# Attention scores of a GNN layer: one product over three bf16 parts side by side, joined on VectorE

## The chip, the cores and the metric

The kernel runs as one program on 1 core of a Trainium2 chip. The metric is the device time in microseconds (us). The core's engines run their own instruction streams and meet at semaphores: TensorE (PE; PEld for its weight loads), VectorE (DVE), ScalarE (ACT), GpSimd (POOL) and SyncE (SP). VectorE, ScalarE and TensorE exchange data in SBUF and in the eight PSUM banks `ps0` to `ps7`.

## What is computed

Four graph layers follow one another over 3125 nodes and 50000 edges (graph attention, two graph convolutions, a convolution with edge attributes, an interaction network). The change lies in the first, the graph attention:

```python
h = (x @ W).reshape(n, NHEAD, OUT_FEATS)
h_l = (a_l * h).sum(-1)
h_r = (a_r * h).sum(-1)
e = h_l[row] + h_r[col]
e = jnp.where(e > 0, e, ALPHA * e)
m = jax.ops.segment_max(e, row, num_segments=n)
ex = jnp.exp(e - m[row])
denom = jax.ops.segment_sum(ex, row, num_segments=n)
att = ex / (denom[row] + 1e-16)
msg = att[:, :, None] * h[col]
out = jax.ops.segment_sum(msg, row, num_segments=n)
```

There are four heads of 64 features. `row` is the edge's source and `col` its destination node here.

## The kernel before

The nodes stand in 25 tiles of 125 rows. The edges are sorted on the device into units of 2 x 128 slots (G = 2), each unit belonging to one tile of nodes. There are 220 units (UNITS), and each edge stage is a software pipeline of turns: in turn v an engine does step k for unit v - k. The first 128 turns are written out (AHEAD; 136 on TensorE), and the rest run in a loop of eight turns a lap (OHS), whose start reads eight tile numbers at once (L396, a TENSOR_LOAD).

For the attention stage the table HMB holds, for each node, eight values: h_l of the four heads and the maximum of the four heads. They are kept as three bf16 parts whose sum is the fp32 value; `split` makes them once ahead of the stage, all first parts of all tiles, then all second, then all third (L1400). The steps of a turn v are:

- VectorE (`attention`, L1428): accumulate the scatter product of unit v - 6 into ACC (L1286); e = h_l + h_r of unit v - 3 (L1443), where h_l is read from PSUM and h_r from the gathered rows `gat`; the one-hot `ohb` of unit v (L1365); the leaky slope (L1448); the first half of the weighing of unit v - 4 by its probabilities (L1453); e minus the maximum, read from PSUM again, which raises `scores` (L1462); the second half of the weighing (L1453).
- ScalarE (`attend`, L897 on): copy the transposed one-hot from PSUM to `ohT` (L901); the exponential of unit v - 3 when `scores` allows (L905); the one-hot of unit v - 4 as fp32, `ohw` (L909); in turns 4 to 127 a share of the degree sums (L917 five times in four turns of each six, L922 in the fifth); the DMA that brings unit v back into `gat` (L927).
- TensorE (`attention`, L1852): the scores products of unit v - 2 (L1860): for each half g three products that add in PSUM, one for each bf16 part, into `ps2` or `ps3`, after waiting for `ohT_ready` and for `scores` of the unit that used that bank before; the transposes of the one-hot of unit v - 1 (L1849); the scatter products of unit v - 5 (L1816), which need `ohw` (`ohw_ready`) and the weighed messages (`msgs`); in every sixth turn of the first part twenty degree products (L1826).

VectorE makes the tile masks for the degree sums in every sixth of those turns (L1407, L1410). GpSimd writes edge records by indirect DMA beside all this (L713).

Every turn of an engine is in program order: an instruction that waits for a semaphore holds those behind it.

## Time and profile before

| | |
|---|---|
| Time, median of 3 runs | 5561.68 us (5557.15 to 5566.94) |
| Time of the profiled execution | 5553.95 us |
| Its span, first to last instruction | 5552.2 us |
| Mean granted TensorE clock | 0.855 |
| Attention stage, first to last scores product | 959.7 to 1493.0 us |
| Scores products L1860 | 1320 |

A row of the profile names the line of the kernel, the engine, the operation, and what it writes and reads. A clock of 1 is 2.4 GHz and 0.5 is 1.2 GHz; these are the two levels. "issue" as the releaser means that the engine waited for nothing that the profile shows.

### The profile page before, as it was taken

The page shows a single profiled execution, that of the slowest core. Times are in us where ns is not written, and L with a number is a line of the kernel's source. Part 1 is how long each engine was busy: PE and PEld are TensorE (multiplying, and loading weights), DVE is VectorE, ACT ScalarE, POOL GpSimd, SP SyncE. Part 2 cuts the span into 40 slices and gives each one's busy share as a digit, 9 for nine tenths or more (in the row PEclk, how much of TensorE's full clock was granted, in tenths as well). Part 3 has the DMA queues.
Part 4 walks back from the last instruction along what each step waited for, and adds up shares of the span by engine and source line. Part 5 has one row for each costly group of instructions (what it writes and reads, how often), then busy time and mean ns, then how long its engine had stood idle before and what let it go on. Part 6 is the DMA issues. An engine that isn't in the chain of part 4 may idle for free.

```text
span 5552.2 us, 100946 instructions
## 1 busy us (share of the span) xinstructions
PE 4083.8 (74%) x20544; PEld 2844.1 (51%) x20545; DVE 3798.6 (68%) x12562; ACT 2442.2 (44%) x7085; POOL 3552.1 (64%) x3691
## 2 busy tenths in 40 slices
PE   4776666888766666777777777777787777877777
PEld 2335555655545454444444446555565555655555
DVE  8998876777765555333566656777766777667776
ACT  1139887784432222000111112555565555655555
POOL 3777767777457775777567771577725777257772
PEclk6786666778878888666699998999999999999999
DMA  6037756666946664333245541466625666256662
GB/s 217 22 90 214 208 180 184 154 158 169 145 133 184 183 184 125 104 105 105 84 116 131 131 131 45 128 183 181 182 76 146 183 182 180 74 152 182 182 181 72
DMA packets 625440, 802.76 MB, mean 145 GB/s; under 512 B 306447, under 2 KB 461320, under 8 KB 625285
## 3 DMA queue, kind: packets, MB, share of 16 engines
q0 software_dynamic: 166784, 419.68, 26.7%
q1 hardware_dynamic: 393708, 294.33, 18.3%
q10 hardware_dynamic: 64792, 87.10, 5.6%
q8 instruction: 46, 0.75, 0.1%
q14 instruction: 110, 0.89, 0.0%
HBM read 637.90 MB, written 161.27 MB: 144 GB/s over the span
## 4 chain that ended last, share of the span: by engine, by line
DVE 24%; issue 20%; POOL 18%; PE 15%; DMA 10%; ACT 6%; DVEq 5%; ACTq 0%; SPq 0%; POOLq 0%
POOL gat L736 18%; DMA gat<-rows,DIDX 6%; DVE msg L1687 6%; PE ps L1762 6%; DVE small L1679 6%; PE ps L1816 5%; DVEq L396 4%; ACT small L975 3%; PE ps L1752 2%; DMA gat<-rows_h,SIDX 2%; DVE wide L1375 1%; PE ps L1860 1%; DVE KEEP L1256 1%; DVE KEEP L1257 1%; DVE KEEP L1259 1%
## 5 line engine op out<-in xcount | busy, mean ns | idle before, releaser
L736 POOL DMA_INDIRECT gat<-rows,DIDX x2640 | 2526.7, 957 | 1444.4 <-issue 712.1
L1286 DVE TENSOR_TENSOR ACC<-ps,ACC 125x256 f32 (+2 forms) x1540 | 635.5, 413 | 847.1 <-PE ps L1816 597.0
L1816 PE MATMUL ps<-msg,ohw 128*125 128x258 f32 (+1 forms) x3520 | 1005.2, 410 | 9.4 <-ACT ohw L965 9.1
L1816 PE MATMUL ps<-gat,oh 128*125 128x256 f32 x1760 | 719.6, 550 | 362.1 <-DMA gat<-rows,DIDX 259.7
L1816 PEld LDWEIGHTS ps<-gat,oh 128*125 128x125 f32 x1760 | 420.6, 265 | 585.0 <-issue 314.2
L1816 PEld LDWEIGHTS ps<-msg,ohw 128*125 128x125 f32 x3520 | 637.9, 201 | 92.3 <-ACT ohw L965 12.8
L1958 PE MATMUL ps<-BT,DH 125*128 x1320 | 367.1, 278 | 404.7 <-DVE msg L1687 279.8
L888 ACT ACTIVATE msg<-oh,gat 128x125 f32<-128x125 f32 x1760 | 522.1, 385 | 223.0 <-DMA gat<-rows_h,SIDX 174.3
L965 ACT ACTIVATE ohw<-DH,small 128x125 f32<-128x125 bf16 x1320 | 454.6, 392 | 336.0 <-DVE small L1674 332.7
L971 ACT ACTIVATE msg<-msg 128x512 f32<-128x512 f32 x660 | 415.7, 630 | 376.8 <-DVE msg L1687 376.8
L1836 PE MATMUL ps<-IDENT,msg 128*125 128x128 f32 x1760 | 394.4, 394 | 199.9 <-ACT msg L888 118.5
L736 POOL DMA_INDIRECT gat<-rows_h,SIDX x440 | 417.7, 949 | 178.5 <-issue 104.3
L1679 DVE BATCH_NORM_STATS2 small<-msg 128x6 f32<-128x256 f32 x1320 | 494.1, 416 | 2.1 <-ACT msg L971 2.1
L713 POOL DMA_INDIRECT by_dst<-BT x400 | 403.4, 1009 | 138.8 <-issue 122.0
L1958 PEld LDWEIGHTS ps<-BT,DH 125*128 125x128 bf16 x1320 | 129.0, 98 | 675.9 <-issue 667.6
L1836 PEld LDWEIGHTS ps<-IDENT,msg 128*125 128x125 f32 x1760 | 339.6, 288 | 254.7 <-ACT msg L888 176.0
L1687 DVE TENSOR_TENSOR msg<-ps,gat 128x512 f32<-128x512 f32 x660 | 444.8, 674 | 12.9 <-DMA gat<-rows,DIDX 10.2
L1274 DVE TENSOR_SCALAR oh<-IOTA,DH 128x125 f32<-128x125 f32 x1320 | 374.8, 343 | 0.1
L1959 PE MATMUL ps<-BT,DH 125*128 x1320 | 365.5, 277 | 0.0
L1961 PE MATMUL ps<-SH,DH 96*128 96x256 bf16 x1320 | 363.2, 275 | 0.0
L1960 PE MATMUL ps<-KEEP,DH 125*128 x1320 | 360.7, 273 | 0.0
L1816 PE MATMUL ps<-msg,oh 128*125 128x256 f32 x880 | 247.3, 404 | 147.7 <-DVE msg L1582 73.8
(299 smaller groups left out, 6755.7 us busy)
## 6 DMA issues: line engine op xcount, KB each, us to landing
DH<-turned_of SPq DMA_DIRECT2D x660, 192.0 KB, 2.7
spill<-gat SPq DMA_DIRECT2D x220, 260.0 KB, 3.0
gat<-spill ACTq DMA_DIRECT2D x220, 260.0 KB
gat<-rows,DIDX POOLq DMA_INDIRECT x2640
turned_of<-msg SPq DMA_DIRECT2D x220, 192.0 KB, 2.1
by_dst<-msg SPq DMA_DIRECT2D x20, 792.0 KB, 16.8
ohT<-by_dst SPq DMA_DIRECT2D x220, 64.0 KB, 2.2
BT<-in_edge_attr SPq DMA_DIRECT2D x50, 250.0 KB
```

What stands on the lines that cost most here:

```text
L713: pool.indirect_dma_start(to_dst, bass.IndirectOffsetOnAxis(ap=lanes_of["dst"][:, k:k + 1], axis=0), lanes_record[:, r, j, :], None).then_ ...
L736: pool.indirect_dma_start(gat[:, r, g, 0:width], None, table, bass.IndirectOffsetOnAxis(ap=index[:, v * G + g:v * G + g + 1], axis=0)).the ...
L888: ins = act.activation(cand[:, r % 2, h, g, :], oh[:, r, g, 0:P], ACT.Identity, bias=gat[:, r, g, D + h:D + h + 1], scale=-BIG)
L965: ins = act.activation(ohw[:, o % 2, g, :], tring[:, k, g * 128:g * 128 + P], ACT.Copy, scale=small[:, 8 + o * 2 + g:9 + o * 2 + g])
L971: act.activation(msg[:, o, :, 0:D], msg[:, o, :, 0:D], ACT.Relu).then_inc(msg_relu, 1)
L1274: ins = dve.tensor_scalar(dest[:, r, g, 0:P], (IOTAB if dest is ohb else IOTA)[:, 0:P], head_[:, bass.ds(col, 1)], None if scale is None e ...
L1286: dve.tensor_tensor(A[:, bass.ds(t * aw, width)], psum[6 + r % 2][0:P, 0:width], A[:, bass.ds(t * aw, width)], ALU.add).then_inc(acc_done, 1)
L1679: ins = dve.bn_stats(small[:, 16 + g * 6:22 + g * 6], msg[:, o, g, 0:D])
L1687: dve.tensor_tensor(msg[:, o, :, 0:D], psum[2 + o % 2][:, :].rearrange("p (g f) -> p g f", g=G), gat[:, o, :, 0:D], ALU.add).then_inc(msgs, 1)
L1816: ins = pe.matmul(psum[6 + r % 2][0:P, 0:width], lhs(g), rhs(g), start=(g == 0), stop=(g == G - 1))
L1836: ins = pe.transpose(psum[2 + 2 * (r % 2) + h // 2][0:P, (h % 2) * 256 + g * 128:(h % 2) * 256 + g * 128 + 128], cand[:, r % 2, h, g, :], ...
L1958: pe.matmul(place, own_T, BTB[0:P, bass.ds(t * 2 * D, D)], start=True, stop=False)
```

## The change

The three bf16 parts of one tile now stand side by side in HMB: 24 columns a tile, 8 for each part. TensorE makes one product of 24 columns per half instead of three of 8 that add in PSUM. VectorE adds the three parts with a `tensor_reduce` from PSUM into 16 columns of `small`. From there it makes e and, later, e minus the maximum, so PSUM is read once. TensorE's wait ahead of the scores products is for the new semaphore `parts_joined` instead of `scores`. `parts_joined` is raised after the reduce. Since there is one link more in VectorE's chain of small operations, each of them moves one place back in the turn: e behind the one-hot, the leak behind the first half of the weighing, the scores behind the second half. In the edge stage later on, only a counter's start changes (`UNITS * 4`).

```diff
-            parts = HMB.rearrange("p (k n) -> p k n", k=3)
-            link(split(link, HM[:, :], [parts[:, k, :] for k in range(3)], wide[:, 0, 0:T * 2 * HEADS]))
+            parts = HMB.rearrange("p (t k c) -> p t k c", k=3, c=2 * HEADS)
+            link(split(link, hm, [parts[:, :, k, :] for k in range(3)],
+                       wide[:, 0, 0:T * 2 * HEADS].rearrange("p (t c) -> p t c", t=T)))
...
-                    cu.at(UNITS + (v - 3) * 2)
-                    hs = psum[2 + o % 2][:, 0:G * 8].rearrange("p (g c) -> p g c", g=G)
+                    cu.at(UNITS + (v - 3) * 3)
+                    hs = small[:, 32 + (o % 2) * 16:48 + (o % 2) * 16].rearrange("p (g c) -> p g c", g=G)
                     e = small[:, o * 8:o * 8 + 8].rearrange("p (g h) -> p g h", g=G)
-                    summed = cu.mark(dve.tensor_tensor(e, hs[:, :, 0:HEADS], gat[:, o, :, D:AW], ALU.add))
+                    joined = cu.mark(dve.tensor_reduce(
+                        hs, psum[2 + o % 2][:, 0:G * 24].rearrange("p (g k c) -> p g c k", g=G, k=3), AX_X, ALU.add))
                 if on(0):
                     hot_pair(ohb[:, r, :, :], psum[4][:, 0:P], v, ALU.is_equal).then_inc(oh_ready, 1)
                 if on(3):
-                    cu.await_(summed)
-                    leaked = cu.mark(dve.scalar_tensor_tensor(e, e, ALPHA, e, ALU.mult, ALU.max))
+                    cu.await_(joined)
+                    dve.sem_inc(parts_joined, 1)
+                    summed = cu.mark(dve.tensor_tensor(e, hs[:, :, 0:HEADS], gat[:, o, :, D:AW], ALU.add))
...
                 if on(3):
+                    cu.await_(summed)
+                    leaked = cu.mark(dve.scalar_tensor_tensor(e, e, ALPHA, e, ALU.mult, ALU.max))
+                if on(4):
+                    weigh(1).then_inc(msgs, 1)
+                if on(3):
                     cu.await_(leaked)
                     dve.tensor_tensor(e, e, hs[:, :, HEADS:], ALU.subtract).then_inc(scores, 1)
-                if on(4):
-                    weigh(1).then_inc(msgs, 1)
...
-                    wait_past(pe, scores, v - 3)
+                    wait_past(pe, parts_joined, v - 3)
                     for g in range(G):
-                        for k in range(3):
-                            ins = pe.matmul(psum[2 + o % 2][:, g * 8:g * 8 + 8], ohbT[0:P, o, g * 128:(g + 1) * 128],
-                                            HMB[:, bass.ds(k * T * 8 + t * 8, 8)], start=(k == 0), stop=(k == 2))
+                        ins = pe.matmul(psum[2 + o % 2][:, g * 24:g * 24 + 24], ohbT[0:P, o, g * 128:(g + 1) * 128],
+                                            HMB[:, bass.ds(t * 24, 24)], start=True, stop=True)
```

VectorE, one turn of the written-out part, before. `msg` is the weighed messages, `small` the scores, `chain_u` the semaphore by which VectorE waits for its own small operations:

```order
L1286 ISA [waits acc_done,part_ready]
L1286 TENSOR_TENSOR ACC<-ps6,ACC 125x260
L1443 TENSOR_TENSOR small<-ps3,gat 128x8 [waits reloaded3,mid_ready]
L1365 TENSOR_TENSOR oh<-ps4,SH 128x250
L1448 SCALAR_TENSOR_TENSOR small<-small 128x8 [waits chain_u]
L1453 TENSOR_TENSOR msg<-gat,msg 128x256 [waits probs]
L1462 TENSOR_TENSOR small<-small,ps3 128x8 [waits chain_u]
L1453 TENSOR_TENSOR msg<-gat,msg 128x256
```

The same turn now:

```order
L1287 ISA [waits acc_done,part_ready]
L1287 TENSOR_TENSOR ACC<-ps6,ACC 125x260
L1445 TENSOR_REDUCE small<-ps3 128x16 [waits reloaded3,mid_ready]
L1366 TENSOR_TENSOR oh<-ps4,SH 128x250
L1452 TENSOR_TENSOR small<-small,gat 128x8 [waits chain_u]
L1457 TENSOR_TENSOR msg<-gat,msg 128x256 [waits probs]
L1466 SCALAR_TENSOR_TENSOR small<-small 128x8 [waits chain_u]
L1457 TENSOR_TENSOR msg<-gat,msg 128x256
L1471 TENSOR_TENSOR small<-small 128x8 [waits chain_u]
```

A reduce stands where e was made. The scores are the last operation of the turn instead of the last but one.

TensorE, one turn, before (`staged` holds HMB; an ISA row computes an address):

```order
L1860 ISA [waits scores]
L1860 MATMUL ps2<-staged,ohT 128x8
L1860 ISA
L1860 MATMUL ps2<-staged,ohT 128x8
L1860 ISA
L1860 MATMUL ps2<-staged,ohT 128x8 x4
L1849 MATMUL ps1<-IDENTB,oh 125x128 [waits ohT_ready,oh_ready]
L1849 MATMUL ps1<-IDENTB,oh 125x128
L1816 MATMUL ps7<-msg,ohw 125x260 [waits acc_done,msgs,ohw_ready]
L1816 MATMUL ps7<-msg,ohw 125x260
```

The same turn now:

```order
L1866 ISA [waits parts_joined]
L1866 MATMUL ps3<-staged,ohT 128x24 x2
L1856 MATMUL ps0<-IDENTB,oh 125x128 [waits ohT_ready,oh_ready]
L1856 MATMUL ps0<-IDENTB,oh 125x128
L1823 MATMUL ps6<-msg,ohw 125x260 [waits acc_done,msgs,ohw_ready]
L1823 MATMUL ps6<-msg,ohw 125x260
```

Four products and two address computations are gone, and the wait ahead of them has another name. The transposes and the scatter products, with their waits, stand as before. ScalarE's order is unchanged.

## Rows read from the trace of the kernel before

**Rows 1.** The page, part 1: busy us (share of the span) and instructions of each engine
```profile
PE 4083.8 (74%) x20544; PEld 2844.1 (51%) x20545; DVE 3798.6 (68%) x12562; ACT 2442.2 (44%) x7085; POOL 3552.1 (64%) x3691
```

**Rows 2.** Windows: length, busy PE PEld DVE ACT POOL, PEclk, DMA, GB/s
```profile
960.00:1280.00 320.00, 263.84 (x1831) 191.75 (x1830) 243.34 (x922) 253.55 (x784) 240.84 (x236) 0.73 0.61 157
1280.00:1500.00 220.00, 183.45 (x1206) 128.20 (x1206) 163.56 (x694) 89.27 (x297) 146.65 (x149) 0.87 0.72 169
1520.00:1600.00 80.00, 50.92 (x215) 34.97 (x214) 52.36 (x172) 35.04 (x85) 26.22 (x25) 0.84 0.34 102
```

**Rows 3.** Waits from 960 to 1280: total us, times, longest
```profile
ACT msg L905 <- DVE small L1462: 43.9, 40, 1.8
PE ps L1860 <- DVE small L1462: 34.0, 22, 2.1
```

**Rows 4.** Waits from 1280 to 1500
```profile
ACT msg L905 <- DVE small L1462: 53.4, 84, 3.1
...
DVE small L1443 <- DMA gat<-spill: 10.5, 10, 2.9
```

**Rows 5.** Timeline at 2.4 GHz: start, us, engine, line, operation [idle before]
```profile
1425.58 0.42 DVE L1286 TENSOR_TENSOR ACC<-ps,ACC 125x260 f32 x1
...
1425.92 0.15 DVE L1443 TENSOR_TENSOR small<-ps,gat 128x8 f32<-128x8 f32 x1
1425.99 0.40 DVE L1365 TENSOR_TENSOR oh<-ps,SH 128x250 bf16<-128x250 f32 x1
...
1426.19 1.10 PE L1816 MATMUL ps<-msg,ohw 128*125 128x260 f32 x4
...
1426.78 0.15 DVE L1462 TENSOR_TENSOR small<-small,ps 128x8 f32<-128x8 f32 x1
...
1426.96 0.21 ACT L905 ACTIVATE msg<-small 128x8 f32<-128x8 f32 x1 [0.18 <-DVE small L1462]
1427.07 0.39 ACT L909 ACTIVATE ohw<-oh 128x250 f32<-128x250 bf16 x1
1427.16 0.41 PEld L1860 LDWEIGHTS ps<-staged,ohT 125*128 125x128 bf16 x6 [0.28 <-issue]
...
1427.44 0.43 DVE L1286 TENSOR_TENSOR ACC<-ps,ACC 125x260 f32 x1 [0.18 <-PE ps L1816]
...
1427.77 0.73 PEld L1816 LDWEIGHTS ps<-msg,ohw 128*125 128x125 f32 x4
...
1427.81 1.11 PE L1816 MATMUL ps<-msg,ohw 128*125 128x260 f32 x4
```

**Rows 6.** Timeline at 1.2 GHz, TensorE's products alone
```profile
1399.88 0.35 PE L1860 MATMUL ps<-staged,ohT 125*128 x6
1400.09 0.45 PE L1849 MATMUL ps<-IDENTB,oh 128*125 128x128 bf16 x2
1400.34 2.04 PE L1816 MATMUL ps<-msg,ohw 128*125 128x260 f32 x4
1402.17 0.34 PE L1860 MATMUL ps<-staged,ohT 125*128 x6
```

**Rows 7.** Timeline of a round in the first part
```profile
1130.13 0.67 DVE L1407 TENSOR_TENSOR KEEP<-IOTA,Y 125x500 bf16<-125x500 f32 x1
...
1133.95 0.21 ACT L905 ACTIVATE msg<-small 128x8 f32<-128x8 f32 x1 [1.60 <-DVE small L1462]
...
1135.81 0.36 ACT L901 ACTIVATE ohT<-ps 125x256 bf16<-125x256 bf16 x1
...
1138.74 0.36 ACT L901 ACTIVATE ohT<-ps 125x256 bf16<-125x256 bf16 x1
...
1140.05 0.52 PE L1860 MATMUL ps<-staged,ohT 125*128 x6 [0.62 <-issue]
```

**Rows 8.** VectorE's groups by form: reduces, xcount, busy us, mean ns
```profile
L1375 DVE TENSOR_REDUCE wide<-ps 125x2 f32<-125x512 f32 x440 | 281.4, 681 | 13.2 <-PE ps L1836 12.4
...
L1343 DVE TENSOR_REDUCE Y<-KEEP 125x400 f32<-125x2000 f32 x3 | 10.7, 3557 | 0.0
```

More of the change, by code:

```diff
@@ L361, in build @@
         hm_ready = sem("hm_ready")
+        parts_joined = sem("parts_joined")
         recip = sem("recip")
@@ L1694, in edge_net @@
                             dve.bn_aggr(msg[:, o, g, D:D + 2], small[:, 16 + g * 6:22 + g * 6]).then_inc(msg_stats, 1)
-                cu0 = UNITS * 3 + s * UNITS
+                cu0 = UNITS * 4 + s * UNITS
                 tiles = tiles_of(DTILE, 7, OHS)
```

## Prediction

> **What bounds the kernel now.** I read the page's engine totals first. No engine is full over the span: TensorE is busy 74% of it and VectorE 68% [rows 1]. A change to one stage is therefore read in that stage. The attention loop runs from about 960 to 1500 us and takes 220 turns, one per unit. It has two parts. In the first 120 turns (960 to 1280) ScalarE and TensorE also build the degree sums. The last 100 turns (1280 to 1500) are attention alone. In both parts TensorE is busy 82 to 83% of the time; ScalarE is busy 79% in the first and 41% in the second. The granted clock of TensorE averages 0.73 and 0.87, which is about 54% and 26% of the time at its lower level of 1.2 GHz [rows 2]. No engine is saturated, so the turns are set by waits around a circle of engines. The list of waits names the circle. ScalarE's exponential stands idle for VectorE's scores (L1462) 43.9 us in the first part and 53.4 us in the second. The scores products also wait for L1462 (34.0 us in the first part) [rows 3, 4].
>
> **The circle of the second part at 2.4 GHz** is read from the timeline of one turn [rows 5]. VectorE starts its turn at 1425.58 with the accumulation, then e = h_l + h_r, the one-hot, the leak, half a weighing, and the scores, which end at 1426.93: 1.35 us. The TensorE turn that waits for these scores loads its first weights at 1427.16 (0.23 later), gets to the scatter's weights at 1427.77 (0.61), and ends at 1427.81 + 1.11 = 1428.92 (1.15). From a scatter's end (1426.19 + 1.10 = 1427.29) to the accumulation it releases (1427.44) is 0.15. That VectorE turn is two turns after the first, so one turn is (1.35 + 0.23 + 0.61 + 1.15 + 0.15) / 2 = 1.75 us. **At 1.2 GHz** TensorE is back to back: scores products at 1399.88, at 1402.17 again, 2.29 us a turn, of which the four fp32 scatter products take 2.04 and the six scores products 0.21 [rows 6].
>
> **Part 1: four of six products go.** Per unit two products of 24 columns replace six of 8, and two of three register operations ahead of them go. At 1.2 GHz the six take 0.21 us, so two thirds is 0.14. At 2.4 GHz the six weight loads spread over 0.41 us [rows 5], so up to 0.27. For 16 more columns a product I add nothing: the scatter's four products of 260 columns in 1.11 us [rows 5] are about 1.1 ns a column even in fp32, 0.02 us a product at most. This is a gain only where TensorE itself is the last to arrive.
>
> **Part 2: TensorE waits for the join instead of the scores.** The wait moves from the scores (1.35 us into VectorE's turn) to the reduce (about 0.34 + 0.2 in). The 0.23 + 0.61 link above disappears from the circle. In its place stands what is late next: the scatter of the same TensorE turn also needs the weighted one-hot of ScalarE (L909). ScalarE issues that strictly behind the exponential (L905), which waits for the scores.
>
> **Part 3: VectorE's turn gets a reduce, and the scores go behind the second weighing.** The trace has no reduce of 48 elements in groups of three. The nearest below is a small operation such as L1443: 0.15 us long, but the next one starts 0.07 after it [rows 5]. The reduces that the trace has are 0.68 us for 512 contiguous PSUM elements and 3.56 us for 2000 strided ones, 1.3 and 1.8 ns an element [rows 8]. Forty-eight elements are 0.06 to 0.09 us on top of the latency. So its slot is 0.07 (free of elements) to 0.24 (0.15 + 0.09, nothing overlapped). I take 0.11, near the lower end, because every small operation in this loop overlaps its tail. The old first sum only changes place. The scores now also wait for the second weighing: a 0.42 us operation (the weighing is one too) lets the next start 0.34 later (1425.58 to 1425.92 [rows 5]). The scores thus end 0.11 + 0.34 = 0.45 us later in the turn, 1.80 instead of 1.35. Behind them are queued, on ScalarE, the exponential, L909, the reload of `gat` and in the first part five degree operations; on TensorE the scatter; and on VectorE the accumulation two turns on.
> [...]
>
> **The new circle.** VectorE start to scores end 1.80; to the exponential 0.03 (1426.93 to 1426.96); to L909 0.11; L909 itself 0.39; to the scatter's weights an estimated 0.05 (as from the scores to the exponential); scatter 1.15; to the accumulation 0.15. This is 3.68 over two turns, 1.84 us: **+0.09 us a turn at 2.4 GHz**. Before, the same circle was 0.45 shorter, 1.62 a turn, and so hidden under 1.75. At 1.2 GHz the scatter is 2.04 + 0.10 instead of 1.15, so (3.68 + 0.99) / 2 = 2.33 against 2.29: **+0.04 us**. VectorE alone needs less: before, its work was 0.34 x 4 + 0.07 x 3 = 1.57, now 1.68.
>
> **Sum, second part.** 11 of the 100 turns are loop boundaries. With 26% of the other 89 at the lower clock: 66 x 0.09 + 23 x 0.04 = 6.9 us. For the 11 boundaries, where VectorE starts reading tile numbers behind its last operation, I add the reduce's slot, 1.2 us. Together **+8 us**. The reload of `gat` (10.5 us of waits now [rows 4]) is issued 0.45 later but has three turns, now 0.27 longer in sum, so at most +0.18 on ten waits, 2 us: left for the range.
>
> **Sum, first part.** Here a round has six turns and the longest chain goes over ScalarE [rows 7]. VectorE's degree operations begin at 1130.13, behind them comes its turn, and the exponential at 1133.95; then L909 and five degree activations, the next ohT copy at 1135.81, one long activation, ohT again at 1138.74, and the scores products that had to wait for it at 1140.05. From there TensorE is back to back for two turns until VectorE's next degree turn. On this chain lie one scores end (+0.45), one whole VectorE turn ahead of the degree operations (+0.11 for the reduce, +0.07 for the scores now behind the weighing), and two TensorE turns with fewer products: 2 x 0.20, half way between 0.14 and 0.27 at the mixed clock of 0.73, = -0.40. Net +0.23 x 20 rounds = **+5 us**. The new semaphore increment and the new layout of HMB (four operations once) are under 1 us.
>
> **Total: +13 us.** The profiled execution took 5553.95 us with a span of 5552.2, so the sum made on it gives 5567. It lies 7.7 us under the median of 5561.68, and since the runs shown are compared by the median I carry the 13 us to that: **5575 us**. The bounds: with the reduce at 0.24 each scores end is another 0.13 later, 0.065 a turn, 13 us; with 0.07 it is 4 us less; with no gain on TensorE in the first part +8, with 0.27 in each turn -3. The forecast's own range is 5563 to 5590.
>
> **Rivals.**
> *The later scores stay hidden, and the kernel gets faster.* TensorE drops out of the scores wait, and the exponential and L909 have enough slack. In rows 5 the scatter's weights load at 1427.77 and L909 ended at 1427.46, a slack of 0.31 against 0.45 of delay. It decides at 0.3: were the slack over 0.45 in most turns, as behind stalls such as a boundary or a late reload, a turn would be bound by VectorE's 1.68 at 2.4 GHz (-0.07) and by 2.29 - 0.14 at 1.2 GHz, and the first part would keep 0.40 a round: 66 x 0.07 + 23 x 0.14 + 20 x 0.40 = 16 us, 5546.
> *The two cancel.* Turns of 1.75 are a mean of a changing pattern. If stalls take up half of each loss and gain, 0 to +6 us remain: about 5564. For it speaks that boundaries, reloads and the lower clock interrupt the circle every few turns; against it that the exponential waits in 84 of about 100 turns [rows 4].
> *The clock.* With fewer products and a longer turn, TensorE's busy share falls from 83% toward 75%. If the granted clock of the second part fell to the first part's 0.73, 28% of 89 turns would go from 1.84 to 2.33: 12 us more, 5587. The rows are divided: 960 to 1280 has 82% busy and a clock of 0.73, 1520 to 1600 has 64% and 0.84 [rows 2]. [...]
>
> **How the numbers follow.** Forecast 50%, cancel 23%, hidden and faster 15%, clock 12%. A difference under 0.2% (11 us, below 5573 and above 5551) is about what a measurement of this kernel can't tell from no change. Of the forecast's 50%, 34 lie above 5573 and 16 below. With the clock (12) and a tail of the cancelling case (2) slower has 48%. Same has 16 + 20 + 2 = 38%. Faster has 13 of the hidden case and 1 of the cancelling: 14%. The range of 5546 to 5592 takes in the forecast's own range, the cancelling case, the clock's 5587, and the hidden case to its centre; some 15% is left out.
>
> **What would show it.** Right: in the profile after, the scores products no longer wait for VectorE's scores; the exponential's idle time behind VectorE grows by tens of us; the scatter's weight load waits for L909; turns at 2.4 GHz go from 1.75 to about 1.85; the reduce lasts about 0.2 with 0.11 to the next start. Wrong: the attention loop ends earlier than 1500 (the hidden case), turns are of equal length and the loss lies in a lower granted clock, the reduce takes over 0.25 us of VectorE, or time moves in a stage outside 955 to 1500, where the change has no work.

## The result and the profile after

The changed kernel takes 5585.04 us (median of 7 runs, 5577.92 to 5587.96), the kernel before in the same comparison 5562.72 us (7 runs, 5557.15 to 5569.06). The ratio is 1.0039, with a 95% interval of 1.0028 to 1.0051: **slower by 0.39%, 22 us (16 to 28)**. The forecast was 5575 us, 13 us slower. The time lies inside the range, and "slower" had the largest chance (0.48); but the forecast's +13 lies under the measured interval.

The page's totals, to be set against [rows 1]:

```profile
PE 4058.7 (73%) x19664; PEld 2819.3 (50%) x19665; DVE 3829.3 (69%) x12782; ACT 2440.3 (44%) x7085; POOL 3549.9 (64%) x3691
```

TensorE has 880 products fewer (220 units times four) and 25 us less to do. VectorE has 220 operations more and 31 us more. Neither says where 22 us went; the stage does. The windows of the attention loop, as in [rows 2]:

```profile
960.00:1280.00 320.00, 247.63 (x1313) 172.29 (x1313) 254.32 (x1017) 246.40 (x767) 239.03 (x239) 0.74 0.60 154
1280.00:1500.00 220.00, 159.72 (x777) 111.57 (x775) 165.11 (x748) 87.19 (x290) 144.51 (x146) 0.83 0.70 163
```

In the first part the granted clock is as before (0.74; 0.73 before). In the second it is lower (0.83; 0.87 before), and TensorE, busy 83% before, is now busy 73%. It waits more. For what it waits, and who else does, is in the waits of the same two stretches. The first part (total us, times, longest), against [rows 3]:

```profile
ACT msg L906 <- DVE small L1471: 58.0, 59, 2.1
...
PEld ps L1823 <- ACT ohw L910: 28.1, 35, 1.3
PE ps L1866 <- DVEq L1451: 24.2, 25, 1.4
```

The second part, against [rows 4]:

```profile
ACT msg L906 <- DVE small L1471: 97.1, 90, 3.0
...
PEld ps L1823 <- ACT ohw L910: 38.1, 56, 1.3
```

The exponential (now L906) waits for the scores (now L1471) 97.1 us instead of 53.4 in the second part. The wait of the scores products for VectorE's scores is gone; in the first part a shorter one for the join (DVEq L1451, 24.2 us instead of 34.0) has taken its place. And there is a wait that the kernel before hardly has: the scatter's weight load (L1823) for ScalarE's `ohw` (L910). Over the whole loop, the idle time ahead of the scatter is, in the kernel after:

```profile
L1823 PE MATMUL ps<-msg,ohw x868: 382/484/797, 965.2 to 1519.6; 128*125 128x260 f32 x174
...
  ACT ohw L910: 135.6, 185
```

and in the kernel before:

```profile
L1816 PE MATMUL ps<-msg,ohw x880: 382/446/797, 965.9 to 1499.5; 128*125 128x260 f32 x176
...
  ACT ohw L909: 1.2, 2
```

(the numbers of the first line are the shortest, median and longest product in ns; those of the second the idle us and times, with the weight load and the product of one turn counted each). Two waits became 185; they lie in 105 of the 220 turns. The products alone stood idle 64 us for `ohw`.

Four turns in a row at 2.4 GHz, from the timeline of the kernel after; VectorE's accumulation (L1287) marks where a turn begins [rows 5]:

```profile
1418.17 0.43 DVE L1287 TENSOR_TENSOR ACC<-ps,ACC 125x260 f32 x1 [0.41 <-PE ps L1823]
...
1419.88 0.43 DVE L1287 TENSOR_TENSOR ACC<-ps,ACC 125x260 f32 x1
...
1420.23 0.20 DVE L1445 TENSOR_REDUCE small<-ps 128x16 f32<-128x48 f32 x1
1420.34 0.41 DVE L1366 TENSOR_TENSOR oh<-ps,SH 128x250 bf16<-128x250 f32 x1
...
1421.49 0.16 DVE L1471 TENSOR_TENSOR small<-small 128x8 f32<-128x8 f32 x1
...
1421.69 0.21 ACT L906 ACTIVATE msg<-small 128x8 f32<-128x8 f32 x1 [0.74 <-DVE small L1471]
1421.80 0.40 ACT L910 ACTIVATE ohw<-oh 128x250 f32<-128x250 bf16 x1
1421.82 0.43 DVE L1287 TENSOR_TENSOR ACC<-ps,ACC 125x260 f32 x1 [0.17 <-PE ps L1823]
...
1422.25 0.73 PEld L1823 LDWEIGHTS ps<-msg,ohw 128*125 128x125 f32 x4 [0.51 <-ACT ohw L910]
1422.25 1.14 PE L1823 MATMUL ps<-msg,ohw 128*125 128x260 f32 x4 [0.37 <-ACT ohw L910]
...
1423.54 0.43 DVE L1287 TENSOR_TENSOR ACC<-ps,ACC 125x260 f32 x1
...
1425.47 0.43 DVE L1287 TENSOR_TENSOR ACC<-ps,ACC 125x260 f32 x1 [0.17 <-PE ps L1823]
```

The new circle can be followed in it: scores done at 1421.65, exponential 1421.69, `ohw` 1421.80 to 1422.20, scatter 1422.25 to 1423.39, and the accumulation that it releases. Scores to exponential is 0.04, to `ohw` 0.11, `ohw` 0.40, to the scatter 0.05, and the scatter 1.14; the prediction had 0.03, 0.11, 0.39, 0.05 and 1.15. The turns alternate between 1.71 and 1.94: (1425.47 - 1418.17) / 4 = 1.83 us, where 1.84 was forecast. Wherever nothing interrupts the second part it has this pattern, most often as 1.68 and 1.97. The mean of all its turns is longer, as the table below shows. The reduce takes 0.20, and the one-hot behind it starts 0.11 after it.

**Where the time went.** I took the start of each of the 220 accumulations from the two traces. First to last is 532.0 us before and 558.6 after, +26.6. Up to the loop the two are alike (968.1 and 967.5). What follows it differs by 7 us (4052.1 and 4059.2), though the change has no work there; over the kernels of this study that rest lay between 4048 and 4062, so I take the 7 for the spread of single executions. The table splits the loop. The records of the granted clock have two levels, 1 and 0.5 (178 records of each in the kernel before, 179 in the kernel after), called 2.4 and 1.2 GHz here; in the kernel before the scatter's products start 0.22 us apart at the one and 0.43 at the other (medians). A turn "at 1.2 GHz" is one in which a scatter product of over 0.56 us starts (at the upper clock nearly all take 0.38 to 0.50). A few turns change sides when the line is drawn elsewhere; the total stays. The 220 starts bound 119 turns of the first part and 100 of the second.

| | before | after | difference |
|---|---|---|---|
| first part, 20 rounds of six turns, less one turn | 314.8 | 324.4 | +9.6 |
| second part, 100 turns | 217.1 | 234.2 | +17.1 |
| of it, turns at 2.4 GHz | 62 of 1.80 | 54 of 1.93 | 54 x 0.13 = 7.0 |
| turns at 1.2 GHz | 27 of 2.25 | 35 of 2.35 | 27 x 0.10 = 2.7 |
| turns gone over to 1.2 GHz | | 8 | 8 x 0.55 = 4.4 |
| loop boundaries | 11 of 4.08 | 11 of 4.33 | 11 x 0.25 = 2.8 |

The last ten turns, written out behind the loop, are in these rows too. They took 19.9 us before and 23.8 after, so 4 of the 17.1 us lie there. The windows of these ten turns, before and after, have granted clocks of 0.83 and 0.71:

```profile
1480.20:1500.10 19.90, 16.95 (x94) 11.27 (x94) 13.99 (x59) 8.34 (x25) 0.88 (x1) 0.83 1.27 131
```

```profile
1502.30:1526.00 23.70, 17.99 (x62) 11.60 (x62) 15.46 (x66) 8.36 (x26) 0.00 (x0) 0.71 1.09 119
```

### The profile page after: what moved, and what is told of

The parts are those of the page before. It is cut to its first block, busy times and chain, and to the rows that moved or that the text cites. A ratio compares the mean times of both kernels' runs of the same rounds, so it can differ in the third digit from the quotient of the medians.

```text
span 5585.3 us, 98884 instructions
## 1 busy us (share of the span) xinstructions
PE 4058.7 (73%) x19664; PEld 2819.3 (50%) x19665; DVE 3829.3 (69%) x12782; ACT 2440.3 (44%) x7085; POOL 3549.9 (64%) x3691
## 4 chain that ended last, share of the span: by engine, by line
DVE 24%; issue 21%; POOL 19%; PE 13%; DMA 10%; ACT 7%; DVEq 5%; ACTq 0%; SPq 0%; POOLq 0%
POOL gat L737 19%; DVE msg L1694 6%; DMA gat<-rows,DIDX 6%; PE ps L1769 6%; DVE small L1686 6%; PE ps L1823 4%; DVEq L397 3%; ACT small L976 3%; DMA gat<-rows_h,SIDX 2%; PE ps L1759 2%; DMA gat<-spill 1%; ACT msg L889 1%; DVE KEEP L1257 1%; DVE KEEP L1258 1%; DVE KEEP L1260 1%
## 5 line engine op out<-in xcount | busy, mean ns | idle before, releaser
L1287 DVE TENSOR_TENSOR ACC<-ps,ACC 125x256 f32 (+2 forms) x1540 | 635.6, 413 | 853.4 <-PE ps L1823 592.2
L1823 PE MATMUL ps<-msg,ohw 128*125 128x258 f32 (+1 forms) x3520 | 1023.8, 416 | 75.5 <-ACT ohw L910 64.2
L1823 PE MATMUL ps<-gat,oh 128*125 128x256 f32 x1760 | 712.8, 546 | 373.5 <-DMA gat<-rows,DIDX 263.4
L1823 PEld LDWEIGHTS ps<-msg,ohw 128*125 128x125 f32 x3520 | 645.0, 204 | 177.0 <-ACT ohw L910 74.4
L1823 PEld LDWEIGHTS ps<-gat,oh 128*125 128x125 f32 x1760 | 417.1, 262 | 594.6 <-issue 318.8
L1823 PE MATMUL ps<-msg,oh 128*125 128x256 f32 x880 | 246.2, 403 | 149.3 <-issue 75.4
```

The source lines that it names most:

```text
L1287: dve.tensor_tensor(A[:, bass.ds(t * aw, width)], psum[6 + r % 2][0:P, 0:width], A[:, bass.ds(t * aw, width)], ALU.add).then_inc(acc_done, 1)
L1823: ins = pe.matmul(psum[6 + r % 2][0:P, 0:width], lhs(g), rhs(g), start=(g == 0), stop=(g == G - 1))
```

## The experiments

The theory is the new circle: scores, exponential, `ohw`, scatter, with its length set by how late in VectorE's turn the scores end. The rivals are the reduce itself, the reshaped products, the clock, and the boundaries. The runs came in three jobs; each ratio is to the kernel before in the same job, whose median was 5558.56 us for E1 to E4, 5552.06 for E5 to E8 and 5553.63 for E9 to E12. "Loop" is first to last accumulation in the profiled execution, split as above.

| | ratio to before | 95% | loop | first part | second part | clock 960:1250 |
|---|---|---|---|---|---|---|
| before | 1 | | 532.0 | 314.8 | 217.1 | 0.74 |
| after | 1.0039 | 1.0028 to 1.0051 | 558.6 | 324.4 | 234.2 | 0.73 |
| E1 after, `ohw` first | 1.0017 | 1.0008 to 1.0027 | 543.8 | 320.3 | 223.5 | 0.71 |
| E2 after, two sums | 0.9997 | 0.9988 to 1.0007 | 519.5 | 302.8 | 216.7 | 0.83 |
| E3 after, six products | 1.0050 | 1.0033 to 1.0067 | 560.3 | 322.4 | 237.9 | 0.76 |
| E4 after, two reduces | 1.0069 | 1.0052 to 1.0085 | 565.4 | 326.8 | 238.6 | 0.73 |
| E5 before, two sums | 0.9977 | 0.9966 to 0.9987 | 518.1 | 307.0 | 211.1 | 0.76 |
| E6 before, `ohw` first | 0.9964 | 0.9952 to 0.9976 | 510.3 | 294.8 | 215.5 | 0.85 |
| E7 after, both | 0.9974 | 0.9963 to 0.9984 | 510.8 | 294.6 | 216.2 | 0.85 |
| E8 after, tile read earlier | 1.0039 | 1.0024 to 1.0054 | 551.6 | 316.1 | 235.5 | 0.79 |
| E9 before, late scores | 1.0044 | 1.0028 to 1.0059 | 553.9 | 323.1 | 230.8 | 0.72 |
| E10 before, filler | 0.9996 | 0.9984 to 1.0007 | 526.4 | 310.0 | 216.5 | 0.80 |
| E11 after, filler | 1.0048 | 1.0030 to 1.0065 | 555.6 | 322.3 | 233.4 | 0.75 |
| E12 before, both | 0.9960 | 0.9945 to 0.9976 | 503.0 | 291.9 | 211.2 | 0.82 |

The order in the table is that of the numbers, not of merit. The three columns of the loop are from one execution of each kernel, and executions of the kernel before spread from 5540.27 to 5567.72 us within one job, so a difference of several us there decides nothing alone. E2's execution was the fastest of its ten (5542.10 us; median 5556.45) and E6's the fastest of its six (5529.53; median 5534.30), so their loops look shorter than the kernels are.

One thing stands out over all of them. The last ten turns take 22.3 to 26.0 us in the seven kernels whose scores are the last operation of the turn (the changed one, E1, E3, E4, E8, E9, E11), at granted clocks of 0.67 to 0.79; they take 17.2 to 19.9 us in the seven others, at 0.83 to 1.00. Whether the clock or the waits come first there is open.

### E1: open the circle at ScalarE

The copy `ohw` goes ahead of the exponential; the lines left out between the two pieces are the exponential.

```diff
+                if on(4):
+                    wait_past(act, part_ready, v - 4 - 1)
+                    act.activation(ohw[:, r % 2, :, :], ohb[:, (r + 4) % OHS, :, :], ACT.Copy).then_inc(ohw_ready, 1)
...
-                if on(4):
-                    wait_past(act, part_ready, v - 4 - 1)
-                    act.activation(ohw[:, r % 2, :, :], ohb[:, (r + 4) % OHS, :, :], ACT.Copy).then_inc(ohw_ready, 1)
```

> The changed kernel with one edit: in ScalarE's turn the fp32 one-hot (ohw) stands ahead of the exponential instead of behind it, so it no longer queues behind the wait for the scores; all results are the same. Theory A (the circle scores, exponential, ohw, scatter, accumulation sets the turn): the circle opens, turns at 2.4 GHz fall from 1.83 to VectorE's own 1.68, the scatter's idle time behind ohw (about 38 us of TensorE in the second part) goes, and the kernel loses most of the 22 us: 5560 to 5570. Theory B (VectorE's own extra work sets the turn): nothing changes, 5580 to 5590. Theory C (lower granted clock after the loss of products): as B.

Measured: 1.0017 against 1.0039, intervals that do not meet (1.0027 and 1.0028). Opening the link gives back a little over half of the loss, less than theory A's "most". The second part falls by 10.7 us, the first by 4. In the waits from 1290 to 1515 the scatter no longer waits for `ohw`; the exponential still waits long, for the scores end as late as before:

```profile
ACT msg L909 <- DVE small L1471: 77.3, 97, 2.6
...
PEld ps L1823 <- issue: 16.7, 36, 1.6
```

So the link over `ohw` is real, and it is not the whole. In the 90 turns of the second part ahead of the last ten, which take 197.3 us before and 210.4 after, E1 takes 198.9: there the loss is nearly gone, and undisturbed turns are 1.68. What stays is the last ten turns (24.6 us), the loop boundaries (4.33 us each, as in the changed kernel) and over half of the first part's loss (320.3 us; 314.8 before, 324.4 after).

### E2: keep the join, take one link out of VectorE's chain

HMB holds h_l - m and alpha h_l - m, so that e - m = max((h_l - m) + h_r, (alpha h_l - m) + alpha h_r): two sums that don't depend on each other and one maximum, in place of sum, leak and difference. The reduce and the two products of 24 columns stay. The scores move back ahead of the second weighing. The lines that make the new table are left out.

```diff
...
-                    summed = cu.mark(dve.tensor_tensor(e, hs[:, :, 0:HEADS], gat[:, o, :, D:AW], ALU.add))
+                    cu.mark(dve.tensor_tensor(e, hs[:, :, 0:HEADS], gat[:, o, :, D:AW], ALU.add))
+                    summed = cu.mark(dve.scalar_tensor_tensor(hs[:, :, HEADS:], gat[:, o, :, D:AW], ALPHA,
+                                                              hs[:, :, HEADS:], ALU.mult, ALU.add))
...
-                    leaked = cu.mark(dve.scalar_tensor_tensor(e, e, ALPHA, e, ALU.mult, ALU.max))
+                    dve.tensor_tensor(e, e, hs[:, :, HEADS:], ALU.max).then_inc(scores, 1)
...
-                    dve.tensor_tensor(e, e, hs[:, :, HEADS:], ALU.subtract).then_inc(scores, 1)
```

> The changed kernel, with the table holding a = h_l - m and b = 0.2 h_l - m, so that the exponent is max(h_r + a, 0.2 h_r + b): two sums side by side and one maximum, three small operations as before but one link less in the chain. The scores move back ahead of the second half of the weighing; the reduce and the two products stay. Theory A: scores end at 1.41 instead of 1.77 us into VectorE's turn, circle (1.41 + 1.89) / 2 = 1.65, under VectorE's own 1.68; the kernel ends at 5550 to 5565. Theory B: VectorE has as many operations as in the changed kernel, 5580 to 5590.

Measured: 0.9997, all of the 0.39% back, with the reduce (the same 197 ns, 220 times) and as many VectorE operations as in the changed kernel. The waits from 1280 to 1500:

```profile
ACT msg L906 <- DVE small L1469: 65.1, 92, 2.8
...
PEld ps L1823 <- ACT ohw L910: 31.6, 59, 1.0
```

The exponential's wait falls from 97.1 to 65.1 us. With the join in place and the scores back ahead of the weighing, the kernel is as fast as before. That alone doesn't make the join cheap, for the edit does more than move the scores. It takes a link out of the chain, which is worth 0.23% without the join (E5); so the fair comparison for the join is E5 with E2. And the second sum, whose end the maximum waits for, ends earlier in the turn than the leak did in the changed kernel, and VectorE's read of the tile number with it (E8; 105 of the loop's 131 reads of one number start within 0.1 us of the second sum's end): the shortest written-out turn is 1.68 us instead of 1.92. No run has the changed kernel with nothing but the scores moved back.

### E3: the four products back

```diff
-                        ins = pe.matmul(psum[2 + o % 2][:, g * 24:g * 24 + 24], ohbT[0:P, o, g * 128:(g + 1) * 128],
+                        for k in range(3):
+                            ins = pe.matmul(psum[2 + o % 2][:, g * 24:g * 24 + 24], ohbT[0:P, o, g * 128:(g + 1) * 128],
                                             HMB[:, bass.ds(t * 24, 24)], start=True, stop=True)
```

> The changed kernel with each of the two products of 24 columns issued three times, each time overwriting the same result (start and stop set), so that TensorE has six products again and all else is as in the changed kernel. It prices what the removal of four products gave. Theory A: in the second part nothing, since TensorE waits for ohw; in the first part 0.2 us in each of two turns a round, 20 rounds: 4 to 10 us slower than the changed kernel, 5587 to 5597. If the products were worth their full 0.14 us a turn at the lower clock everywhere: 20 us and more, over 5605. Theory C (clock): the clock of the second part goes back from 0.83 to 0.87 and the kernel gets faster, under 5580.

Measured: 1.0050 against 1.0039; the intervals overlap widely. Four products more a turn are worth some 6 us, or nothing that these runs can tell. In the first part, where the prediction had booked a gain of 8 us from them, the profiled execution is no longer with six products (322.4) than with two (324.4).

### E4: the reduce twice

```diff
+                    dve.tensor_reduce(
+                        wide[:, o, 0:16].rearrange("p (g c) -> p g c", g=G),
+                        psum[2 + o % 2][0:P, 0:G * 24].rearrange("p (g k c) -> p g c k", g=G, k=3), AX_X, ALU.add)
                     joined = cu.mark(dve.tensor_reduce(
```

> The changed kernel with a second reduce like the first, into unused columns, right ahead of it: it adds the slot of one more reduce (0.11 us) to VectorE's turn and the same delay to the scores. Theory A (circle over two turns): half of it a turn at 2.4 GHz, 0.055, and at the lower clock 0.055; plus the full 0.11 x 2 a round in the first part: 4 + 1 + 4 to 5 us, so 5592 to 5599. Theory B (VectorE's own length): 0.11 a turn in all 220, 24 us, over 5605.

Measured: 1.0069 against 1.0039, +0.30% or 17 us by the medians and 7 us in the loops of the two profiled executions. Both reduces are seen at their price:

```profile
1420.00 0.20 DVE L1445 TENSOR_REDUCE wide<-ps 125x16 f32<-125x48 f32 x1
1420.11 0.20 DVE L1448 TENSOR_REDUCE small<-ps 128x16 f32<-128x48 f32 x1
1420.22 0.41 DVE L1366 TENSOR_TENSOR oh<-ps,SH 128x250 bf16<-128x250 f32 x1
```

0.11 us each from start to start. VectorE's time ahead of the scores is therefore on the circle; one slot of 0.11 costs 0.03 to 0.08 us a turn. The 17 lies above what the circle gives (0.11 / 2 x 220 = 12), the 7 below it; the size stays as uncertain as that.

### E5: the two sums without the join

The kernel before with E2's two sums read from PSUM (six products, no reduce, TensorE waits for the sums). The lines of the table and of `low` are left out.

```diff
...
-                    summed = cu.mark(dve.tensor_tensor(e, hs[:, :, 0:HEADS], gat[:, o, :, D:AW], ALU.add))
+                    cu.mark(dve.tensor_tensor(e, hs[:, :, 0:HEADS], gat[:, o, :, D:AW], ALU.add))
+                    summed = cu.mark(dve.scalar_tensor_tensor(low, gat[:, o, :, D:AW], ALPHA, hs[:, :, HEADS:],
+                                                              ALU.mult, ALU.add))
...
-                    leaked = cu.mark(dve.scalar_tensor_tensor(e, e, ALPHA, e, ALU.mult, ALU.max))
+                    dve.tensor_tensor(e, e, low, ALU.max).then_inc(scores, 1)
...
-                    wait_past(pe, scores, v - 3)
+                    if not isinstance(v, int) or v > 3:
+                        pe.wait_ge(chain_u, UNITS + (v - 3) * 2)
```

> The kernel before, with six products adding in PSUM and no reduce, but with the table of a = h_l - m and b = 0.2 h_l - m: VectorE makes h_r + a and 0.2 h_r + b straight from PSUM, one after the other, then their maximum behind the one-hot. TensorE waits for these two sums and not for the scores. Same results. Theory A: VectorE's turn stays at 1.55, the scores end at 0.96 instead of 1.30 us, the circle over ScalarE is (0.96 + 1.89) / 2 = 1.43 and out of the way, and turns at 2.4 GHz are bound by VectorE or TensorE at 1.6 instead of 1.75; turns at 1.2 GHz stay at 2.25; a round of the first part gets 0.4 shorter: 66 x 0.15 + 20 x 0.4 = 18 us, so 5535 to 5550, faster than both kernels. Theory B (VectorE's number of operations sets the turn): no change against the kernel before, 5555 to 5565.

Measured: 0.9977, faster than both kernels. PSUM is given back early here too, without a reduce. Against E2 (0.9997), which differs by the join and the form of the products, it is 0.20% better: on that comparison the join with fewer products costs about 11 us even where the scores are not late. That is half of what the whole change cost, so the join is no small part of the price. What the change wanted, PSUM released before the scores are done, is to be had more cheaply.

### E6: `ohw` first, in the kernel before

The edit of E1 on the kernel before.

> The kernel before with one edit: ohw ahead of the exponential in ScalarE's turn. Theory A: before the change the circle over the exponential and ohw was hidden (1.62 against 1.75), so in the second part the turns at 2.4 GHz stay at 1.75; in the first part ScalarE's chain gets 0.3 shorter in one turn of six, up to 6 us. Together 5552 to 5562. If the edit gives the 14 us that it gave on the changed kernel, the circle was no new bound of the change: 5545 to 5549.

Measured: 0.9964, the largest gain of one edit on the kernel before, and more than either expectation. The second part hardly moves (215.5 against 217.1), as it must if the link over ScalarE was hidden there. The first part loses 20.0 us, 1.0 a round. In the kernel before, ScalarE stands idle 1.60 us for the scores of the round and makes `ohw` only behind them [rows 7]; in E6 the copy lies in that gap:

```profile
1122.48 0.36 ACT L901 ACTIVATE ohT<-ps 125x256 bf16<-125x256 bf16 x1
1122.75 0.40 ACT L904 ACTIVATE ohw<-oh 128x250 f32<-128x250 bf16 x1
1124.96 0.21 ACT L908 ACTIVATE msg<-small 128x8 f32<-128x8 f32 x1 [1.81 <-DVE small L1462]
1125.07 0.38 ACT L917 ACTIVATE KEEP<-IOTA,Y 125x125 bf16<-125x125 f32 x1
```

`ohw` no longer stands between the exponential and the degree activations, 0.30 us of ScalarE's chain. That is 6 of the 20 us. Together with it the granted clock of the stretch went from 0.74 to 0.85:

```profile
960.00:1250.00 290.00, 228.90 (x1763) 166.30 (x1764) 233.81 (x888) 239.61 (x753) 216.88 (x214) 0.85 0.64 163
```

Whether the clock rose because the rounds got shorter or the rounds got shorter because it rose is what E10 asks.

### E7: both edits on the changed kernel

E2's diff and E1's.

> The changed kernel with both edits, two sums and one maximum, and ohw ahead of the exponential. Theory A: two sums alone already took the circle under VectorE's 1.68 a turn, so ohw first adds little: 0 to 8 us under e2, mostly in the first part, 5548 to 5557. If the two gains add (29 + 14): 5540 to 5545.

Measured: 0.9974, 5540.22 us, the time that was expected if the two gains add. Theory A forecast 5548 at the least and missed. Against E2 the copy of `ohw` first is worth 0.23% here, as much as on the changed kernel (0.22%), although E2 has already shortened the circle. In the profiled executions 8 us lie in the first part, where the clock stands at 0.85 again. The second part gains nothing (216.2 against 216.7), as theory A has it; what it missed is the gain in the first part, as in E6. E12, the same two edits without the join, is at 0.9960; the intervals overlap, so between these two the price of the join can't be told.

### E8: VectorE's tile number read ahead of the last operation

In the written-out turns VectorE's sequencer reads the number of the next turn's tile (L397, a TENSOR_LOAD of 0.30 us) ahead of the accumulation. It begins just behind the end of the leak, the operation that the scores wait for. In the kernel before, the read begins at 1133.6, 0.05 us behind the end of the leak (L1448) and 0.13 behind the start of the first weighing. In the kernel after, the leak (L1466) stands behind the first weighing, and the read begins at 1104.0, again 0.05 behind its end and now 0.13 behind the start of the second weighing. In both kernels 108 of the loop's 131 reads of one number start within 0.1 us of the leak's end. Two turns with nothing to wait for, first to second accumulation, of before and of after:

```profile
1132.61 0.42 DVE L1286 TENSOR_TENSOR ACC<-ps,ACC 125x260 f32 x1
...
1133.35 0.16 DVE L1448 SCALAR_TENSOR_TENSOR small<-small 128x8 f32<-128x8 f32 x1
...
1134.17 0.42 DVE L1286 TENSOR_TENSOR ACC<-ps,ACC 125x260 f32 x1
```

```profile
1102.58 0.42 DVE L1287 TENSOR_TENSOR ACC<-ps,ACC 125x260 f32 x1
...
1103.77 0.16 DVE L1466 SCALAR_TENSOR_TENSOR small<-small 128x8 f32<-128x8 f32 x1
...
1104.18 0.16 DVE L1471 TENSOR_TENSOR small<-small 128x8 f32<-128x8 f32 x1
1104.50 0.43 DVE L1287 TENSOR_TENSOR ACC<-ps,ACC 125x260 f32 x1 [0.17 <-issue]
```

1.56 us and 1.92 us. The reduce's slot explains 0.11 of the difference and the small operation behind the weighing some 0.08; the 0.17 that are left are "issue": the accumulation waits for its own sequencer. E8 reads the number for turn v + 1 between the two weighings of turn v.

```diff
-                    accumulate(0, v - 6, (r + 2) % RING, tiles.at(v, r), AW)
+                    accumulate(0, v - 6, (r + 2) % RING, ahead.pop(v) if isinstance(v, int) and v in ahead else tiles.at(v, r), AW)
...
+                if isinstance(v, int) and 6 <= v + 1 < AHEAD:
+                    ahead[v + 1] = tiles.load(v + 1 - 6, 1)[0]
```

> The changed kernel with one edit in the turns that are written out: VectorE's sequencer reads the number of the next tile between the two halves of the weighing instead of behind the scores. The trace of the changed kernel shows that read (0.30 us) starting 0.13 behind the second weighing, and the shortest turns there are 1.93, where 1.55 stood before and 1.68 were forecast. Theory D (the read behind the scores is a bound of its own): the shortest turns go to 1.68 and the first part gets 3 to 10 us shorter, 5575 to 5582. Theory A alone (rounds there are bound by the chain over ScalarE): the shortest turns go to 1.68, but the rounds stay at 16.2 to 16.3 us, 5582 to 5588.

Measured: such a turn now takes 1.70 us:

```profile
1097.99 0.42 DVE L1287 TENSOR_TENSOR ACC<-ps,ACC 125x260 f32 x1
...
1099.69 0.41 DVE L1287 TENSOR_TENSOR ACC<-ps,ACC 125x260 f32 x1
```

The first part is 8 us shorter in the profiled execution, within theory D's 3 to 10, but the ratio is 1.0039, that of the changed kernel. With 4 runs and this interval 8 us can neither be shown nor ruled out. What is shown is the local price, 0.22 us a turn that waits for nothing else; what it is worth to the whole stays open.

### E9: only the late scores, in the kernel before

```diff
-                if on(3):
-                    cu.await_(leaked)
-                    dve.tensor_tensor(e, e, hs[:, :, HEADS:], ALU.subtract).then_inc(scores, 1)
                 if on(4):
                     weigh(1).then_inc(msgs, 1)
+                if on(3):
+                    cu.await_(leaked)
+                    dve.tensor_tensor(e, e, hs[:, :, HEADS:], ALU.subtract).then_inc(scores, 1)
```

> The kernel before with one part of the change alone: the scores stand behind the second half of the weighing. Six products, no reduce, TensorE still waits for the scores. The circle formula, with the scores' end at 1.64 instead of 1.30 us: over TensorE's wait (1.64 + 0.23 + 0.61 + 1.15 + 0.15) / 2 = 1.89 us a turn at 2.4 GHz instead of 1.74, 2.3 at 1.2 GHz, and 0.3 more at each of the 11 loop boundaries (tile numbers are read behind the scores): 58 x 0.15 + 31 x 0.05 + 11 x 0.3 = 13 us in the second part, 0.34 a round in the first, 7: ratio 1.003 to 1.004, about what the whole change cost. Theory B (VectorE's own length): the same operations, ratio 1.000.

Measured: 1.0044, as much as the whole change. No join, no reshaped product, no new semaphore; one small operation of 0.15 us trades places with one of 0.42. Its circle goes over another engine, as the waits from 1290 to 1515 show:

```profile
ACT msg L905 <- DVE small L1464: 65.5, 94, 2.3
DVE ACC L1286 <- PE ps L1816: 30.9, 55, 1.6
...
PE ps L1860 <- DVE small L1464: 17.9, 35, 1.8
```

TensorE still waits for the scores here, 35 times, and the scatter never for `ohw`. Worked out as in the prediction, with the scores 0.34 later, it is (1.69 + 0.23 + 0.61 + 1.15 + 0.15) / 2 = 1.92 us a turn at 2.4 GHz; the trace has 55 such turns of 1.96 in the mean, 1.88 in the median. So the release of TensorE by the join did do something: it took this circle away, and left the one over `ohw`.

The 0.3 us that the expectation added at each loop boundary did not come: the boundaries are 3.86 us in the mean and 3.83 in the median (4.08 and 3.83 before). And the shortest written-out turn is 1.55, as before. Here the scores are last, but the leak stands where it stood:

```profile
1137.09 0.42 DVE L1286 TENSOR_TENSOR ACC<-ps,ACC 125x260 f32 x1
...
1137.83 0.15 DVE L1448 SCALAR_TENSOR_TENSOR small<-small 128x8 f32<-128x8 f32 x1
...
1138.57 0.15 DVE L1464 TENSOR_TENSOR small<-small,ps 128x8 f32<-128x8 f32 x1
1138.64 0.42 DVE L1286 TENSOR_TENSOR ACC<-ps,ACC 125x260 f32 x1
```

The tile number's read starts 0.05 behind the leak's end in this turn, at 1138.03, as in both kernels; 108 of the loop's 131 reads of one number start within 0.1 us of the leak's end in E9 too. So the read went with the leak here and not with the operation that is last, and E9 is the late scores without the late read. Late scores alone cost 0.44%, the join where the scores are early 0.20% (E5 and E2), and the whole change 0.39%. The parts don't add; that the early release of PSUM with the fewer products gives back the difference is likely, but no run shows it alone.

### E10 and E11: filler products where TensorE waits

Eight products of 100 columns with zero weights, which add zeros to the bank of the degree sums, ahead of the scores products in every sixth turn of the first part, on the kernel before (E10) and the changed one (E11).

```diff
+            link(dve.memset(wide[:, 1, 0:64], 0.0))
...
+            zeros = wide[:, 1, 0:64].bitcast(BF16)
...
+                if isinstance(v, int) and 14 <= v < AHEAD and (v - 4) % 6 == 4:
+                    for k in range(8):
+                        pe.matmul(psum[5][0:P, 0:4 * T], zeros[:, 0:P], IDENTB[0:P, 0:4 * T], start=False, stop=False)
```

> The kernel before with eight more bf16 products of 100 columns (0.05 to 0.1 us each) in every sixth turn of the first part, ahead of the scores products that wait about 1.2 us for VectorE's scores behind its degree operations; they add zeros to the degree sums, so the results are the same. It asks whether the idle gap there lowers TensorE's clock for what follows. Theory C (the granted clock of the first part, 0.74, is set by such gaps, and e6 gained 20 us since it came to 0.85): the clock of the first part rises towards 0.8 and more, and the loop gets 5 to 15 us shorter although work is added: ratio 0.997 to 0.999. Theory A without the clock: the products lie in the gap and cost nothing, or up to 0.3 us a round: ratio 1.000 to 1.001.

> The same eight products a round added to the changed kernel, whose first part has a clock of 0.73. Theory C: the clock rises and the kernel gets 5 to 15 us faster than the changed kernel: ratio 1.001 to 1.003 against the kernel before. Theory A without the clock: ratio 1.004 to 1.005.

Measured: 0.9996 and 1.0048; neither differs from the kernel it was made from by more than the intervals. On the kernel before the granted clock of the stretch rises from 0.74 to 0.80 and the first part is 4.8 us shorter in the profile:

```profile
960.00:1250.00 290.00, 235.87 (x1807) 178.49 (x1808) 222.81 (x844) 229.92 (x715) 216.07 (x211) 0.80 0.61 156
```

So a higher clock, brought about in this way, brings little. If 0.06 of clock go with 4.8 us, 0.11 would go with about 9, an estimate from one execution each. With the 6 us of the `ohw` link that leaves some 5 of E6's 20 unaccounted for. On the changed kernel the clock rises by 0.02 only, and the first part by no more than the spread.

What sets the granted clock no run shows. The filler went with a rise from 0.74 to 0.80 (E10), yet over the runs more work on TensorE from 960 to 1250 doesn't go with a higher clock: E2 has TensorE busy 212.6 of 290 us at a clock of 0.83, E10 235.9 at 0.80, the kernel before 239.5 at 0.74.

### E12: both edits on the kernel before

E5's diff and E1's.

> The kernel before with the two sums from PSUM and one maximum (e5) and ohw ahead of the exponential (e6); no reduce. Same results. Theory A: e5 gained in both parts (5 us by turns of 1.59 at 2.4 GHz in the second part), e6 20 us in the first alone, so together about 25 us: ratio 0.995 to 0.996, the fastest of all. If both gains of the first part are the same one, ratio 0.9955 to 0.9965.

Measured: 0.9960 [0.9945 to 0.9976], 5532.52 us, the shortest loop of all (503.0 us). It beats both kernels by more than its interval; against E6 (0.9964) alone it is not to be told apart by the times, though its second part is 4 us shorter.

## Why the prediction was right, and where it was not

**The direction and the mechanism: right.** The scores wait of TensorE went; the exponential's wait grew by 44 us in the second part; the scatter waits for `ohw` in 105 turns instead of 2; the undisturbed turn is 1.83 us for 1.84 forecast. E1 (opening the circle) and E2 (shortening it) each give back what they should in sign, and E9 shows the late scores alone at the price of the whole. The size was missed in both parts, by about the same factor: +8 forecast and +17.1 measured in the second, +5 and +9.6 in the first.

**The reduce's slot: right.** 0.11 us was taken between 0.07 and 0.24; 0.11 was measured, twice in E4. In the timeline of the kernel after the one-hot starts 0.09 us before the reduce ends (1420.34 against 1420.23 + 0.20), and over the loop the step from a reduce to the one-hot is 0.11 us (0.114 in the median of 217).

**The undisturbed turn was taken for the mean of all: mis-sized.** +0.09 x 66 turns was the term at 2.4 GHz, with 1.75 as the starting point. The mean there was 1.80 before and is 1.93 after, +0.13: 7.0 us on 54 turns. At 1.2 GHz +0.04 was forecast and +0.10 measured, 2.7 us on 27 turns instead of 1. The last ten turns lose most: 0.4 us each, 4 us in all, where the sum had 0.09 or 0.04. The late reloads, left for the range, moved nothing: VectorE waited for them 10.5 us in the second part before and after.

**The clock: booked at nothing in the sum, 4 us in the trace.** It stood as a rival with a chance of 12% and 12 us, by a fall of the clock to 0.73. It fell to 0.83, and eight turns went over to the lower level, 0.55 us each. The main case and this rival were not exclusive, and treating them so left the 4 us out of the sum.

**The loop boundaries: mis-sized.** 11 x 0.11 was forecast, the reduce's slot alone; the mean grew by 0.25 and the median by 0.43 (3.83 to 4.26). The prediction said that VectorE starts reading tile numbers behind its last operation; this step failed. At a boundary the read of eight numbers starts 0.52 to 0.59 us behind the end of the leak, in the kernel before, in the changed one and in E9 alike (ten of the eleven boundaries of each). The change put the leak behind the reduce and the first weighing, 0.45 us later, and the read went with it. E9, where only the scores moved, left the boundaries at 3.83 in the median. The chain of work in the kernel after, from 1290 to 1500, has the read (DVEq L397) as pieces of its own:

```profile
1335.01 1.89 DVEq L397
...
1353.26 2.03 DVEq L397
```

**The first part: +5 forecast, +9.6 measured.** The step that failed is "one whole VectorE turn ahead of the degree operations", taken at +0.18 (0.11 for the reduce, 0.07 for the last slot). A written-out turn without waits grew from 1.56 to 1.92, +0.36, half of it by the same read. With it the round's sum is 0.45 + 0.36 - 0.40 = 0.41, or 8 us. The -0.40 in it, for fewer products in two TensorE turns, is not confirmed: E3 shows no loss in the first part when they are put back. Which of the other terms is then too large stays open.

**VectorE's floor of 1.68 a turn** held in the loop's short turns (1.68 to 1.71), and in written-out turns only where the tile number is read earlier (E2: 1.68, E8: 1.70); in those of the changed kernel it was 1.92.

**Hidden and faster, and cancel,** together 38%: both fell. The slack of `ohw` was 0.31 us against 0.45 of delay, and it decided as computed.

## What to carry to other kernels

Ask of every operation that is moved back by one place what is queued strictly behind its consumer: here a copy that needs nothing of the scores stood behind the exponential, and scores that ended 0.45 us later became 0.13 us a turn in the mean, by a scatter two engines away. Put work that doesn't depend on a wait ahead of it in an in-order queue; that alone (E6) was worth 0.36%, nearly what the change cost. And look at what a sequencer does between turns: here a register read of 0.30 us began 0.05 us behind the end of the leak, and a turn that waits for nothing else took 1.92 us with it there and 1.70 with it put earlier (E8).

## What the runs showed of the hardware

- The reduce of 48 PSUM elements a partition in threes (L1445 of the changed kernel) takes 0.20 us on VectorE (198 ns in the mean), and the next operation starts 0.11 us after it; E4 has the same two figures for both of its reduces.
- VectorE's read of one tile number from `STILE` in SBUF (a TENSOR_LOAD) takes 0.30 to 0.31 us in the median in the kernel before, the changed one, E2 and E9, and its read of eight 1.89 to 2.03 us.
- In these four kernels the read of one number began 0.05 us behind the end of the operation that the last step of the scores waits for: the leak (in E2 the second sum). That holds for 108 of the loop's 131 such reads in the kernel before, in the changed one and in E9, and for 105 in E2. The scores are the last operation of the turn in the changed kernel and in E9, and the last but one in the other two.
- In the changed kernel the leak ends 0.45 us later in the turn than before (1.35 against 0.90 us after the start of the accumulation), and 0.17 us of "issue" stood ahead of the next accumulation (at 1104.50). In E9, with only the scores later, none did (at 1138.64).
- One copy moved on ScalarE (E6) went with a rise of TensorE's granted clock from 0.74 to 0.85 in the stretch from 960 to 1250. Filler products on TensorE (E10) brought it to 0.80, with no time that could be measured (ratio 0.9996, 0.9984 to 1.0007).
